# Weight splits of the third feed-forward and the fourth mixture moved in time and place, in an eight-core transformer kernel

### What is the reference?

```
x = x + L2_xattn(layernorm(x), ctx)   # third attention, ends: out.reshape(B, N, C) @ Wp + bp
x = x + L2_ffn(layernorm(x))          # bit_linear: x and weights quantised (ternary weights)
x = x + L3_xattn(layernorm(x), ctx)   # k = rms_norm(ctx @ Wk), v = ctx @ Wv; softmax(q k) v @ Wo
x = x + L3_ffn(layernorm(x))          # below

def L3_ffn(x):
    shared = silu_and_mul(x @ shared_gate_up_w.T) @ shared_down_w.T
    shared = shared * sigmoid(x @ shared_gate_w.T)
    probs = softmax(x @ gate_w.T)
    routing_weights, selected_experts = top_k(probs, 2)
    for e in range(8):
        w_e = where(selected_experts == e, routing_weights, 0).sum(-1)
        combined += w_e[:, None] * (silu_and_mul(x @ w13[e].T) @ w2[e].T)
    return shared + combined
```

### What does the change do?

- The key and value weights' rounding and rests now follow the loop of the third attention on ScalarE and GpSimd: the key weights at once, the value weights when the last product is done, then the first context block. The rounded parts lie in other places of the arena, as four groups of 128 words, and so does the scratch of `sizes_scalar`.
- The third feed-forward no longer begins with them.
- In the fourth feed-forward GpSimd makes the rests of the first three blocks in front of its part of the layer norm, and ScalarE's rounding no longer waits for the fourth attention's residual.
- There the exponentials and the sigmoid signal `chosen` one by one; VectorE waits for the second only where it copies the finished weights.

```diff
--- before.py
+++ after.py
@@ -439,8 +439,6 @@
             def round_w(eng, b):
 
                 if b == 0:
-                    if not split_early:
-                        eng.wait_ge(x_done, k)
                     eng.wait_ge(*weights_in)
                 after(eng, ab, block(b - DEEP + 1))
                 nc.scalar.activation(w_h[:, b % DEEP], wab[:, :, :, b * P:(b + 1) * P], ACT.Copy).then_inc(rounded, 1)
@@ -532,6 +530,8 @@
                 vs.mark(nc.vector.tensor_tensor(we[:, :, 0:8], w_one, w_two, ALU.add))
                 vs.wait()
 
+                if not biased:
+                    eng.wait_ge(chosen, once + 1)
                 vs.mark(nc.vector.tensor_copy(parts3[:, :, 0, :], we))
                 vs.wait()
                 vs.mark(nc.vector.tensor_tensor(rest, we, parts3[:, :, 0, :], ALU.subtract))
@@ -569,13 +569,13 @@
 
             def gpsimd(gs):
                 eng = gs.eng
-                ln_gpsimd(gs, k)
                 if not split_early:
                     rest_w(eng, 0)
                     rest_w(eng, 1)
                     if down_parts:
                         rest_w2(eng, 0)
                     rest_w(eng, 2)
+                ln_gpsimd(gs, k)
                 if between and not split_early:
                     between.zero()
                 for b in range(NB):
@@ -602,7 +602,7 @@
                     nc.scalar.activation(rw[:, :, 0], diff[:, :, 0], ACT.Sigmoid)
                     nc.scalar.activation(rw[:, :, 1], diff[:, :, 0], ACT.Sigmoid, scale=-1.0).then_inc(chosen, 1)
                 else:
-                    nc.scalar.activation(ex, diff, ACT.Exp)
+                    nc.scalar.activation(ex, diff, ACT.Exp).then_inc(chosen, 1)
                     nc.scalar.activation(we[:, :, 8], lg[:, :, 8], ACT.Sigmoid).then_inc(chosen, 1)
                 for b in range(NB):
                     if b == 1:
@@ -1479,6 +1479,8 @@
                 nc.gpsimd.memset(less, -float(BASE)).then_inc(zeroed, 1)
                 for n in range(N):
                     rounded(gs, n)
+                weights3_rest(eng)
+                context3_rest(eng, FIRST3)
 
             def scalar(ss):
                 eng = ss.eng
@@ -1514,9 +1516,10 @@
                     if i:
                         copied_second(eng, i - 1)
 
-                eng.wait_ge(pv, N)
-                scratch = nT[:, 0, :, :].rearrange("p c q -> p (c q)")
+                weights3_round(eng, (pv, N))
+                scratch = A[:, A_WORDS - 1280:A_WORDS - 256].bitcast(F16)
                 sizes_scalar(0, scratch)
+                context3_round(eng, FIRST3)
                 eng.wait_ge(atr, 1)
                 nc.scalar.activation(aT, ps[:, 0, :].rearrange("p (k t) -> p k t", k=KB), ACT.Copy).then_inc(acp, 1)
                 for n in (1, 2):
@@ -1742,8 +1745,6 @@
 
             def gpsimd(gs):
                 ln_gpsimd(gs, 5)
-                weights3_rest(gs.eng)
-                context3_rest(gs.eng, FIRST3)
                 for b in range(KEYS3_BETWEEN):
                     keys3_gpsimd(gs, b)
                     context3_rest(gs.eng, b + SLOTS3)
@@ -1765,8 +1766,6 @@
                     after(eng, om, t)
                     nc.scalar.activation(hqT, banked(HT, BF16).rearrange("p (k t) -> p k t", k=HB), ACT.Copy).then_inc(hc, 1)
 
-                weights3_round(eng)
-                context3_round(eng, FIRST3)
                 at = {2: [(turned, 0)], 3: [(silu, 0)], 6: [(hidden_turned, 0), (silu, 1)], 8: [(hidden_turned, 1)]}
                 for b in range(KEYS3_BETWEEN):
                     keys3_scalar(ss, b)
@@ -1851,10 +1850,11 @@
         def place3(at, shape):
             return carve(C_r, at, C_WORDS)(shape, F32R)
 
-        late_val, late_q, free3 = G3 * CT + (LAST3 + 1) * G3 * P, 18688, K3.at[0]
-        wk_h, wk_l = (place3(late_val + n * KB * G3 * P, [KB, G3 * P]) for n in range(2))
-        wv_h = place3(late_q, [KB, G3 * P])
-        wv_l = [place3(at, [G3 * P]) for at in (late_val + 2 * KB * G3 * P, late_q + KB * G3 * P)]
+        late_q, free3 = 18688, K3.at[0]
+        late_k = C_r[:, 0:G3 * CT].rearrange("p (g b w) -> p b g w", g=G3, b=CTILES)[:, LAST3 + 1:CTILES]
+        wk_h, wk_l = late_k[:, 0:KB], late_k[:, KB:2 * KB]
+        wv_h = place3(late_q, [KB, G3, P])
+        wv_l = [late_k[:, 2 * KB], place3(late_q + KB * G3 * P, [G3, P])]
         x3_h = [place3(at, [KB, P]) for at in (late_q + (KB + 1) * G3 * P, free3, free3 + KB * P)]
         rounded3, rests3 = EXPERT_ROUNDED, EXPERT_PARTS
         ROUNDED3, RESTS3 = 17, 16
@@ -1866,20 +1866,22 @@
         def columns3(b):
             return slice(b * P, (b + 1) * P)
 
-        def weights3_round(eng):
-
-            eng.wait_ge(x_done, 5)
-            eng.wait_ge(f2_sums, 3)
+        def groups3(x):
+            return x.rearrange("p k (g e) -> p k g e", g=G3)
+
+        def weights3_round(eng, products_done):
+
             eng.wait_ge(*a3_in)
-            nc.scalar.activation(wk_h, a3_wk, ACT.Copy).then_inc(rounded3, 1)
-            nc.scalar.activation(wv_h, a3_wv, ACT.Copy).then_inc(rounded3, 1)
+            nc.scalar.activation(wk_h, groups3(a3_wk), ACT.Copy).then_inc(rounded3, 1)
+            eng.wait_ge(*products_done)
+            nc.scalar.activation(wv_h, groups3(a3_wv), ACT.Copy).then_inc(rounded3, 1)
 
         def weights3_rest(eng):
             eng.wait_ge(rounded3, ROUNDED3 + 1)
-            nc.gpsimd.tensor_tensor(wk_l, a3_wk, wk_h, ALU.subtract).then_inc(rests3, 1)
+            nc.gpsimd.tensor_tensor(wk_l, groups3(a3_wk), wk_h, ALU.subtract).then_inc(rests3, 1)
             eng.wait_ge(rounded3, ROUNDED3 + 2)
             for kb in range(KB):
-                last = nc.gpsimd.tensor_tensor(wv_l[kb], a3_wv[:, kb, :], wv_h[:, kb, :], ALU.subtract)
+                last = nc.gpsimd.tensor_tensor(wv_l[kb], groups3(a3_wv)[:, kb], wv_h[:, kb], ALU.subtract)
             last.then_inc(rests3, 1)
 
         def context3_round(eng, b):
@@ -1899,7 +1901,8 @@
                 nc.tensor.wait_ge(rests3, RESTS3 + parts3_step(b))
             for kb in range(KB):
                 if FIRST3 <= b <= LAST3:
-                    m = three(to, (x3_h[b % SLOTS3][:, kb, :], ctxT_r[:, kb, columns3(b)]), (w_high[:, kb, :], w_low[kb]), kb == 0, kb == KB - 1)
+                    m = three(to.rearrange("p (g e) -> p g e", g=G3), (x3_h[b % SLOTS3][:, kb, :], ctxT_r[:, kb, columns3(b)]), (w_high[:, kb], w_low[kb]),
+                              kb == 0, kb == KB - 1)
                 else:
                     m = nc.tensor.matmul(to, ctxT[:, kb, columns3(b)], w[:, kb, :], start=kb == 0, stop=kb == KB - 1)
             return m
@@ -1930,7 +1933,7 @@
                 pe.wait_ge(v3_cp, CTILES - LATE)
             else:
                 after(pe, k3_read, b - 1 if b == CTILES - LATE + 2 else b)
-            m = project3(ps[:, keys3_bank(b), :], b, a3_wk, wk_h, [wk_l[:, kb, :] for kb in range(KB)])
+            m = project3(ps[:, keys3_bank(b), :], b, a3_wk, wk_h, [wk_l[:, kb] for kb in range(KB)])
             m.then_inc(k3m, 1)
             if b < CTILES - LATE:
                 values3_tensor(b, V3B)
```

### What does the profiler show before the change?

The page is one execution under the profiler, slowest core; times in us unless marked ns, Lnnn a source line. Parts: engine busy times, 40 slices in busy tenths (PEclk is TensorE's granted clock), DMA queues, the critical chain, the costliest instruction groups (busy, mean ns, idle before and its releaser), DMA issues.

```text
span 587.5 us, 9942 instructions; the slowest of 8 cores (576.0 to 587.5 us)
## 1 busy us (share of the span) xinstructions
PE 476.9 (81%) x3722; PEld 344.0 (59%) x3753; DVE 392.3 (67%) x813; ACT 295.4 (50%) x606; POOL 243.6 (41%) x272
## 2 busy tenths in 40 slices
PE   2997899988589283688888876688989989957996
PEld 2553778855434132366666664366648779946985
DVE  4566586765779983699999993859523254226776
ACT  3564454544300311799999996366653354214441
POOL 2203256322203500366677661878763300033782
PEclk9999799997778566588899996899999966997899
DMA  8991000049100008920000000000090050000000
GB/s 191 278 312 27 1 1 2 1 131 308 67 1 0 0 0 248 326 82 2 2 2 2 3 2 1 0 0 1 1 303 2 2 161 0 1 0 1 1 2 18
DMA packets 7527, 36.47 MB, mean 62 GB/s; under 512 B 2261, under 2 KB 3333, under 8 KB 5560
## 3 DMA queue, kind: packets, MB, share of 16 engines
q1 hardware_dynamic: 7480, 35.84, 20.1%
HBM read 35.58 MB, written 0.26 MB: 61 GB/s over the span
## 4 chain that ended last, share of the span: by engine, by line
PE 50%; DVE 24%; issue 11%; ACT 7%; POOL 5%; DMA 2%; SPq 1%; DVEq 0%; POOLq 0%
PE ps L376 11%; DVE arena_a L1455 4%; PE ps L2161 3%; ACT arena_a L1507 3%; PE ps L1306 3%; PE ps L2168 2%; PE ps L2123 2%; PE ps L1229 2%; PE ps L1556 2%; PE ps L660 2%; DMA ctxT<-in_ctxT 2%; PE ps L1098 2%; ACT arena_c L1420 2%; DVE xn L168 2%; PE ps L1547 1%
## 5 line engine op out<-in xcount | busy, mean ns | idle before, releaser
L1455 DVE TENSOR_SCALAR_CACHE_REDUCE arena_a<-ps,arena_c 128x1024 bf16<-128x1024 f32 x64 | 83.9, 1310 | 6.6 <-PE ps L1547 3.4
L1507 ACT ACTIVATE arena_a<-ps,arena_c 128x1024 f32<-128x1024 f32 x64 | 76.4, 1194 | 3.9 <-DVE arena_a L1455 3.9
L456 POOL TENSOR_TENSOR arena_c_r<-arena_a,arena_c_r 128x512 fp32r<-128x512 f32 x33 | 44.0, 1334 | 65.8 <-ACT arena_c_r L446 65.2
L376 PE MATMUL ps<-arena_c_r 128*128 128x256 f32 (+1 forms) x378 | 69.6, 327 | 0.9 <-DVE arena_c_r L564 0.9
L376 PEld LDWEIGHTS ps<-arena_c_r 128*128 128x128 f32 x378 | 54.8, 205 | 6.0 <-DVE arena_c_r L564 1.1
L1556 PE MATMUL ps<-ident_hf,arena_a 128*128 128x128 f16 x512 | 41.9, 229 | 16.7 <-ACT arena_c L1420 9.9
L1556 PEld LDWEIGHTS ps<-ident_hf,arena_a 128*128 128x128 f16 x512 | 31.9, 102 | 35.6 <-POOL arena_a L1406 28.1
L149 POOL TENSOR_SCALAR var_e<-bn_mv 128x2 f32<-128x2 f32 x8 | 1.5, 191 | 106.9 <-DVE bn_mv L161 106.9
L1547 PE MATMUL ps<-arena_c 128*128 128x512 bf16 x98 | 35.9, 431 | 4.5 <-ACT arena_c L1496 1.5
L1406 POOL TENSOR_SCALAR arena_a<-arena_a,arena_c 128x1024 f32<-128x1024 f32 x32 | 35.8, 1119 | 3.1
L1406 POOL TENSOR_SCALAR arena_a<-arena_a 128x1024 f32<-128x1024 f32 x32 | 33.5, 1046 | 2.5
(11 more groups left out here) (324 smaller groups left out, 1152.5 us busy)
## 6 DMA issues: line engine op xcount, KB each, us to landing
arena_a<-in_m_wa SPq DMA_DIRECT2D x1, 2176.0 KB, 9.7
arena_a<-in_m_wb SPq DMA_DIRECT2D x1, 2176.0 KB, 15.9
arena_b<-in_m_w SPq DMA_DIRECT2D x1, 2176.0 KB, 9.7
ctxT<-in_ctxT SPq DMA_DIRECT2D x2, 1024.0 KB, 12.4
arena_a<-in_m_wa SPq DMA_DIRECT2D x1, 2048.0 KB, 15.4
arena_a<-in_m_wb SPq DMA_DIRECT2D x1, 2048.0 KB, 21.1
arena_a<-in_m_w SPq DMA_DIRECT2D x1, 2048.0 KB, 28.1
arena_a<-in_ctx SPq DMA_DIRECT2D x1, 2048.0 KB, 10.7
```

Of the source, the lines that this page charges most:

```text
L376: m = nc.tensor.matmul(to, a, b, start=start and n == 0, stop=stop and n == 2, **kw)
L456: nc.gpsimd.tensor_tensor(w_l[:, b % DEEP], wab[:, :, :, b * P:(b + 1) * P], w_h[:, b % DEEP], ALU.subtract).then_inc(rests, 1)
L1455: nc.vector.tensor_scalar(scaled, score(i, half), nsq[:, j, h:h + 1], start, ALU.mult, ALU.min, accum_out=bias[:, i % 2, half:half + 1]).t ...
L1507: nc.scalar.activation(part(n, half, ex), score(n, half), ACT.Exp, scale=sq[:, j, h:h + 1], bias=bias[:, n % 2, half:half + 1], accum_out= ...
```

### What were the times without the change?

| | before |
|---|---|
| time, median of 3 runs | 585.54 us (585.13 to 585.62) |
| profiled execution's own time | 589.26 us |
| its span, slowest core (cores 576.0 to 587.5) | 587.5 us |
| granted TensorE clock of the cores | 0.869 to 0.914 of full speed |
| busy TensorE, VectorE, ScalarE, GpSimd | 81%, 67%, 50%, 41% |
| share of the chain that ended last: PE, DVE, issue, ACT, POOL | 50%, 24%, 11%, 7%, 5% |

### Faster or slower?

Change in run time: -0.4%.

| | before | after |
|---|---|---|
| median of 20 runs | 584.83 us | 581.53 us |
| lowest of them | 582.93 us | 579.62 us |
| profiled execution's own time, its span | 589.26, 587.5 us | 583.03, 581.1 us |
| spans of the cores | 576.0 to 587.5 us | 570.2 to 581.1 us |

The ratio of after to before is 0.996, 95% interval 0.9941 to 0.9979: 2.3 us faster by the ratio (1.2 to 3.5), 3.3 us by the medians. 580.2 us was forecast, and 5.4 us of gain.

What follows compares the result with a forecast made beforehand. It took the chain of waits that ends last, in serial stretches where TensorE idles, as the bound: -2.9 + 1.0 - 1.9 - 1.6 = -5.4 us, so 580.1 us. It expected 580.2 us, between 577.6 and 583.0.

Steps and rivals of the forecast that it cites:

- The layer norms: Third and fourth feed-forward: without GpSimd's weight subtractions beside them, two VectorE operations fall from 3.71 and 2.61 us to 0.74.
- The price in front of the third attention's residual: End of third attention: ScalarE's copy 0.5 us later, five small VectorE operations an estimated 0.5 us longer; +1.0 us.
- its way to end slower: VectorE operations before the projection stretched about 3.5 us, fourth feed-forward's 3.5 us lost to lower clock; 587 us, slower 0.03.
- The fourth feed-forward's sum: Fourth feed-forward's start: layer norm -1.9 us, TensorE's idle time before the transposes -1.6 us; then two blocks' products end last.
- a lower clock there: Fourth feed-forward's loop: a lower granted clock could take the 3.5 us gained in that feed-forward.

### Why the prediction's range held and its sum did not

The change made the kernel 2.3 us faster by the ratio (0.996, interval 0.9941 to 0.9979) and 3.3 us by the medians, 581.53 against 584.83 us. The forecast was 580.2 us, with 577.6 to 583.0 as its range, and a gain of 5.4 us. The direction was right and the time lies in the range; the gain was overstated, because one price was too small by 2.5 us and another, 0.9 us in the loop of the fourth feed-forward, was missing. That the time still fell in the range is partly luck: two gains came out larger than counted, by 0.5 us and on some cores by 1.1 us, and the kernel before had a median of 584.83 us in the 20 executions and not the 585.54 us that the forecast started from.

**Main cause of the measured gain: the fourth feed-forward's start.** From the fourth attention's residual add to TensorE's transposes of the routing weights it took 16.5 us before and 11.9 to 12.1 us after on four cores (12.5 to 13.1 on the others). With this part of the change alone the kernel had the same 12.0 us, and its four stages around the change (end of the third attention, third feed-forward, start and loop of the fourth) summed to 125.2 to 125.4 us on seven of eight cores against 130.3 before, as little as the whole change reached on its three best cores (125.4 to 125.6).

**The layer norms, a step that held.** The forecast said that the two operations fall from 3.71 and 2.61 us to 0.74 once GpSimd has no weights to subtract beside them. After, they took 0.74 and 0.73 us. The third feed-forward's stage fell from 59.6 to 56.2 us, 3.4 instead of the 2.9 counted, because the small operations behind the norm had been held too (a scaling of 128x2 elements took 0.40 us before and 0.17 after).

**The price in front of the third attention's residual, the step that failed.** The forecast put it at 1.0 us, 0.5 for ScalarE's added roundings and an estimated 0.5 for VectorE beside the key weights' subtraction. It was 3.5 us: the stage went from 7.9 to 11.4 us on every core. The key weights' subtraction (2.35 us) starts as VectorE's small operations do, and those that read two operands from SBUF wait for it to end: the first, of 128x32 elements, took 2.13 us instead of 0.18. All 3.5 us are this blocking: VectorE's operations took 5.1 us to the end of the scaling instead of 1.5, and ScalarE's copy came 0.04 us behind TensorE's transposes, no later than before. With GpSimd's subtractions held until VectorE had scaled the output, the stage took 8.0 to 8.3 us, the subtractions still ended 4 us before the layer norm, and on four cores the gain behind it stayed at 3.4 us (the four others had a half-clock stretch there and took 57.7 to 59.2 us). Only then does ScalarE's work show, with 0.3 us. So moving the splits turned a wait in the layer norm into one of the same size in front of the projection: +3.5 and -3.4 us. The prediction named this as half of its way to end slower and priced it rightly at 3.5 us, but the sum held 0.5 us for it; the row to read was the layer norm's own, where a 0.41 us operation had taken up to 2.43 beside the same subtraction.

That is what the Trainium skill states in "SBUF — State Buffer", section "SBUF: two separate sides": VectorE and GpSimd share a pair of ports that is "an **exclusive lock**, not a bandwidth split", taken by VectorE's two-port modes and by its operations with two SBUF inputs while GpSimd reads SBUF, and the loser waits for the whole instruction. The trace agrees: the addition ended 0.05 us behind the subtraction, while a reciprocal with one small input kept its 0.35 us.

**The fourth feed-forward's sum, right in kind and low in size.** The forecast was 1.9 us for the norm and 1.6 us for TensorE's idle time in front of the transposes, 3.5 together, after which the products of two blocks would end last. So it came: those 24 products began 1.9 us or more earlier (7.2 to 7.6 us behind the attention's residual add instead of 9.4), and the idle time behind them, 1.6 to 1.9 us before, was gone on seven cores and 0.36 us on the eighth. On three cores the products took 5.47 us at a clock of 0.50, about as before (5.1 to 5.45 at 0.51 to 0.56), and the gain was the 3.5 us of the forecast. On three others they took 4.4 us at 0.67, and the gain was 4.6 us: the difference is the granted clock under these products, which the forecast did not count. Each half alone gave about 2 us: 14.5 us with the separate signal alone, 14.3 to 14.7 with the rests moved and the signal kept together.

**The loop behind, which the sum left out.** The prediction feared a lower clock there. The opposite cost the time. On five of eight cores the loop of 17 blocks took 47.1 to 47.4 us, with the granted clock at 1.00 in the window from 4 to 10 us behind the transposes; on the three cores with 0.72 there it took 45.8 to 45.9. Before, all eight cores had 0.65 to 0.72 and took 45.7 to 46.8, mostly 46.3. The low part is VectorE's subtraction that makes the rest of a block's hidden values; the rest is GpSimd's subtraction for a later block's weights. At half clock TensorE's first full block takes 3.2 to 4.2 us, VectorE gets ahead of it, and from then on issues each block's low part 0.23 us before GpSimd starts the next rest: 0.46 us, and a block every 2.56 us. At full clock the block takes 2.41 us, VectorE does not get ahead, and each low part runs into a rest of 1.29 us and takes 1.03 to 1.3 us, with a block every 2.8 us. That the collision is the cause was shown by making only a quarter of each rest (part of the product then comes from old values): seven cores at full clock then took 44.0 to 44.5 us, and a block took 2.56 us again. With the separate signal alone all eight cores had the full clock and the long loop (47.0 to 47.3 us); with the whole fourth feed-forward's part alone none had either (45.8 us). Holding the rest until the low part was made took the collision away too, but left TensorE waiting, 48.0 us and more, and settles nothing.

**The sum as it came out**, for the four stages around the change: 130.3 us before; 125.4 to 125.6 on the three best cores after; 127.5 to 128.8 on the other five, 1.5 to 2.8 us less than before. On three of these five it is +3.5 for the third attention, -3.4 for the third feed-forward, -3.5 for the fourth's start and +0.9 for its loop: -2.5 us, where the forecast had -5.4. One of the five was the slowest core in 15 of the 20 executions, which fits the measured 2.3 to 3.3 us; only one execution was traced, so that they had the long loop in the others is not shown. Why the clock is full at the loop's start on some cores and not on others was not settled.

### What carries over to other kernels?

Work of GpSimd that is moved away from a VectorE chain lands beside another one: list what VectorE does in the new place, and charge each operation with two SBUF inputs the whole rest of the GpSimd instruction beside it, however small it is (2.13 us for one of 0.18), and the layer norm's scaling too (up to 2.43 us for 0.41). Here a wait in front of the subtractions kept 3.2 us more. Where a loop of three engines is nearly balanced, look at the order in which the two that block each other start: here a faster clock in the first blocks settled the loop in the worse order until its last blocks.

### What did the runs show of the hardware that was not expected?

- A full granted clock at the start of the loop made it longer: 47.1 to 47.4 us at 1.00 against 45.8 to 45.9 us at 0.72 for the same instructions, and 44.0 us at 1.00 once the subtraction beside VectorE was short.
- Blocking works both ways: the subtraction of the first context block, 0.73 us when alone, took 1.17 us beside VectorE's scaling of the attention output. A rest of 1.29 us took 1.38 when VectorE's low part had begun 0.23 us ahead of it.
- The granted clock behind an idle stretch of TensorE differed between cores of one execution. With exponentials and sigmoid signalled together and the rests moved, TensorE idled 2.6 us in front of the transposes on six cores, had 0.54 to 0.55 in the following window and took 4.21 us for a block of 18 products; on the two others it idled 2.2 us, had 1.00 and took 2.41 us.
